# Routed experts and the six later stages in one block, with their downs taken token tile by token tile

**Profile.** The page is one execution under the profiler, slowest core; times in us unless marked ns, Lnnn a source line. Parts: engine busy times, 40 slices in busy tenths (PEclk is TensorE's granted clock), DMA queues, the critical chain, the costliest instruction groups (busy, mean ns, idle before and its releaser), DMA issues. The chain is left out here.

```text
span 394.4 us, 9200 instructions; the slowest of 8 cores (388.4 to 394.4 us)
## 1 busy us (share of the span) xinstructions
PE 359.4 (91%) x3256; PEld 269.2 (68%) x3256; DVE 243.5 (62%) x786; ACT 256.2 (65%) x597; POOL 157.0 (40%) x333
## 2 busy tenths in 40 slices
PE   3879899999999888899999899999897799999996
PEld 1656565665666554468798656799664468999996
DVE  5587587877788762429756387487776864422213
ACT  3387697887788776577775356623573478696562
POOL 7556566653652222628987451341212101000000
PEclk9989999999999999999999899999999999999999
DMA  4464646455565900285110469631500000000000
GB/s 114 112 166 113 152 122 171 142 139 144 175 163 129 271 10 2 40 169 208 48 35 2 101 167 286 266 80 40 216 2 2 2 2 2 2 2 1 8 2 7
DMA packets 39941, 37.60 MB, mean 95 GB/s; under 512 B 3749, under 2 KB 36952, under 8 KB 38872
## 3 DMA queue, kind: packets, MB, share of 16 engines
q1 hardware_dynamic: 39896, 37.01, 34.2%
HBM read 29.78 MB, written 7.21 MB: 94 GB/s over the span
## 5 line engine op out<-in xcount | busy, mean ns | idle before, releaser
L746 DVE TENSOR_REDUCE a_nmax<-bank 128x2 f32<-128x512 f32 x128 | 82.7, 687 | 27.2 <-PE bank L450 26.6
L677 ACT ACTIVATE a_probs<-bank 128x512 f32<-128x512 f32 x128 | 70.7, 607 | 13.6 <-PE bank L473 12.8
L473 PE MATMUL bank<-qs,ks 128*128 128x256 bf16 x256 | 49.7, 278 | 2.9 <-ACT qs L645 2.2
L450 PE MATMUL bank<-ks,qs 96*128 96x256 bf16 x256 | 50.1, 278 | 2.2 <-DMA ks<-a_k_dram 1.7
L2395 PE MATMUL bank<-xnT,expert_weights 128*128 128x128 f32 x384 | 47.1, 277 | 0.0
L2395 PEld LDWEIGHTS bank<-xnT,expert_weights 128*128 128x128 f32 x384 | 44.6, 192 | 0.3 <-issue 0.2
L1989 DVE TENSOR_REDUCE h_nmax<-bank 128x2 f32<-128x512 f32 (+1 forms) x48 | 29.1, 640 | 11.7 <-PE bank L1975 8.9
L487 PE MATMUL bank<-a_probs,vaug 128*32 128x256 f32 x512 | 34.3, 385 | 2.3 <-ACT a_probs L677 2.1
L473 PEld LDWEIGHTS bank<-qs,ks 128*128 128x128 bf16 x256 | 21.3, 98 | 18.6 <-issue 7.8
L1367 PE MATMUL bank<-xnT,expert_weights 128*128 128x256 f32 x132 | 31.0, 384 | 1.4 <-PEq L89 1.0
L2069 ACT ACTIVATE own_probs<-bank 128x512 f32<-128x512 f32 (+1 forms) x48 | 25.1, 561 | 7.8 <-PE bank L2058 7.1
(11 more groups left out here) (342 smaller groups left out, 755.2 us busy)
## 6 DMA issues: line engine op xcount, KB each, us to landing
expert_weights<-in_f_weights SPq DMA_DIRECT2D x8, 1024.0 KB, 11.7
expert_weights<-in_f_weights SPq DMA_DIRECT2D x8, 792.0 KB, 7.2
ks<-a_k_dram SPq DMA_DIRECT2D x32, 96.0 KB, 3.9
expert_weights<-in_f_weights SPq DMA_DIRECT2D x4, 768.0 KB, 14.1
qs<-a_q_dram SPq DMA_DIRECT2D x14, 192.0 KB, 3.3
a_k_dram<-a_parts SPq DMA_DIRECT2D x8, 192.0 KB, 2.2
a_q_dram<-a_parts SPq DMA_DIRECT2D x7, 192.0 KB, 2.2
ks<-a_k_dram SPq DMA_DIRECT2D x6, 192.0 KB, 3.2
```

The costliest lines, as they stand in the source:

```text
L450: i = pe.matmul(bank[:, t * S:(t + 1) * S], q[:, t * P:(t + 1) * P], k, start=True, stop=True)
L473: i = pe.matmul(bank[:, t * S:(t + 1) * S], k[:, t * P:(t + 1) * P], q, start=True, stop=True)
L677: act.activation(probs[:, h % (2 * QUARTER), :], c.psum[SCB[(H * b + h) % len(SCB)]][:, :], ACT.Exp, scale=SCALE).then_inc(exp_done, 1)
L746: dve.tensor_reduce(nmax[:, h // 8, :, h % 8], c.psum[MAXB[h % 2]][:, :].rearrange("p (t k) -> p t k", t=2), AXX, ALU.max, negate=True).th ...
```

**Starting point.**

| what | us |
|---|---|
| median of 3 runs | 397.92 (397.29 to 400.31) |
| the profiled execution's own time | 396.25 |
| its span, slowest core (all: 388.4 to 394.4) | 394.4 |
| TensorE busy | 359.4 (91%) |
| ScalarE busy | 256.2 (65%) |
| VectorE busy | 243.5 (62%) |
| GpSimd busy | 157.0 (40%) |
| f0 in the trace | 160.6 to 216.8 |
| a1 to f3 | 217.5 to 394.4 |

**Reference program.**

```python
w, idx = _gate(xf, wg)             # softmax, best 4 of 8 groups, best 4 of 32 experts
pos = (jnp.cumsum(oh, axis=0) * oh).sum(-1) - 1
keep = pos < cap                   # cap = int(1.25 * N * K / E)
...
h = jax.nn.silu(jnp.einsum('ecd,edh->ech', xe, w1)) * jnp.einsum('ecd,edh->ech', xe, w3)
out = jnp.einsum('ech,ehd->ecd', h, w2) * buf_w.reshape(E, cap, 1)
y = jnp.zeros((N + 1, DIM), x.dtype).at[buf_tok].add(out.reshape(E * cap, DIM))[:N]
z = jax.nn.silu(xf @ sw1) * (xf @ sw3) @ sw2
return (y + z).reshape(shape)
```

**Change tried.** The generic function for expert stages in a block of its own goes. A class `Routed` does f0 inside the block of a1 to f3, so one barrier less stands between them. A down is now an item of one token tile and two experts (the shared expert is the 17th item), tile 0's items first and then tile 1's. Items with even numbers go by ScalarE and GpSimd, the others by VectorE. The gated rows `hidden` are written over the up weights of their own expert, which are dead by then; routing tables lie in query buffers and in xn. Tile 0's opening of a1 stands among tile 1's downs. Warming matmuls at the seam are gone. Keys and values of a3, masks, routers and base terms stand elsewhere in the lists, and the lists of a1 to f3 are changed in many small places (cut here).

```diff
+class Routed:
+    UP_BANKS, DOWN_BANKS, LOGITS, COUNTS = (6, 7, 0, 1), (2, 3, 7, 5), 4, 5
+    ITEMS = E // 2 + 1
...
+        self.w = slab[:, 0:self.EXPERTS * 3 * P].rearrange("p (e h) -> p e h", e=self.EXPERTS)
+        self.hidden = self.w[:, :, 0:self.COLUMNS]
...
+    def members(self, k):
+        return (2 * k, 2 * k + 1) if k < self.E // 2 else (self.E,)
...
+    def on_vector(self, k):
+        return k % 2 == 1 or k == self.ITEMS - 1
...
+    def down(self, pe, t, k):
+        before = self.nth(t, k) - len(self.DOWN_BANKS)
+        if before >= 0:
+            self.wait_taken(pe, *divmod(before, self.ITEMS))
...
+        for j, e in enumerate(self.members(k)):
+            i = pe.matmul(self.down_bank(t, k)[:, j * D:(j + 1) * D], self.hidden[:, e, t * P:(t + 1) * P],
+                          self.w[:, e, 2 * P:3 * P], start=True, stop=True)
+        i.then_inc(self.down_ready, 1)
...
+    def weigh_down(self, act, t, k):
+        n = self.done(t, k)[1] - 1
...
+        at_least(act, self.summed, n - self.SCALED + 1)
+        for j, e in enumerate(self.members(k)):
+            i = act.activation(self.scaled_out[:, n % self.SCALED, j, :], self.down_bank(t, k)[:, j * D:(j + 1) * D], ACT.Copy,
+                               scale=self.W[:, t, e:e + 1])
+        i.then_inc(self.weighed, 1)
...
+    def pool_sum(self, pool, t, k):
+        n = self.done(t, k)[1] - 1
+        pool.wait_ge(self.weighed, n + 1)
...
+            i = pool.tensor_tensor(self.pooled[:, :, :], self.pooled[:, :, :], new, ALU.add)
+        i.then_inc(self.summed, 1)
...
     @block.tensor
     def _(pe):
-        keep_warm(c, pe, MAX1, HEAD_WARM)
+        f0.tensor_ups(pe)
+        f0.down(pe, 0, 0)
...
+        f0.down(pe, 1, 5)
+        f1.spread_base(pe)
+        f0.down(pe, 1, 6)
+        f0.down(pe, 1, 7)
+        f0.down(pe, 1, 8)
+        f0.down(pe, 1, 9)
         a1.turn(pe, 0)
+        f0.down(pe, 1, 10)
+        f0.down(pe, 1, 11)
         a1.query(pe, 0)
-        a1.turn(pe, 1)
-        a1.query(pe, 1)
+        f0.down(pe, 1, 12)
+        f0.down(pe, 1, 13)
+        f0.down(pe, 1, 14)
+        f0.down(pe, 1, 15)
         a1.place(pe, 0, 0)
+        f0.down(pe, 1, 16)
         a1.place(pe, 0, 1)
-        a1.place(pe, 1, 0)
         a1.max_scores(pe, 0, 0)
...
     @block.scalar
     def _(act):
+        f0.scalar_ups(act)
         act.activation(own.warm[:, 0:1], c.ones[:, 0:1], ACT.Exp)
+        f0.weigh_down(act, 0, 0)
+        f0.weigh_down(act, 0, 2)
...
     @block.gpsimd
     def _(pool):
         chain = Chain(pool, own.pool_own)
         chain(pool.memset(own.minus_half[:, :], -0.5))
-        a1.root(chain, pool, 0)
-        a1.root(chain, pool, 1)
         for h in own.halves:
             chain(pool.memset(h.nparts[:, :, :], 0.0))
             pool.memset(h.nparts[:, :, 0:1], 1.0).then_inc(own.parts_cleared, 1)
+        f0.gpsimd_ups(chain, pool)
+        keys2.gpsimd_masks(chain, pool)
+        f0.pool_sum(pool, 0, 0)
+        f0.pool_sum(pool, 0, 2)
+        f0.pool_sum(pool, 0, 4)
+        f0.pool_sum(pool, 0, 6)
+        f0.pool_sum(pool, 0, 8)
+        f1.make_router(pool)
+        f0.pool_sum(pool, 0, 10)
+        f0.pool_sum(pool, 0, 12)
+        f0.pool_sum(pool, 0, 14)
+        f0.pool_total(pool, 0)
+        f0.pool_sum(pool, 1, 0)
+        f0.pool_sum(pool, 1, 2)
+        a1.root(chain, pool, 0)
+        f0.pool_sum(pool, 1, 4)
         a1.add_bias(pool, 0)
...
```

More of the change, by code:

```diff
@@ L1090, in scalar_values, with gpsimd_masks @@
                        ACT.Copy).then_inc(self.v_copied, 1)
-    def gpsimd_masks(self, pool):
-        chain = self.chain = Chain(pool, self.own)
+    def gpsimd_masks(self, chain, pool):
         if self.key_mask:
@@ L1217, in experts @@
[L1217 to L1226, removed]
@@ L1254, in experts @@
[L1254 to L1258, removed]
@@ L1270, in experts @@
[L1270 to L1296, removed]
-            if during is not None:
-                during(sp)
-            if host is not None:
-                host.stack(sp)
@@ new lines, in mine @@
+        def mine(name):
+            return sem(f"{tag}_{name}")
+        self.w = slab[:, 0:self.EXPERTS * 3 * P].rearrange("p (e h) -> p e h", e=self.EXPERTS)
+        self.hidden = self.w[:, :, 0:self.COLUMNS]
+        width = self.SLOTS * self.COLUMNS
+        self.act_out, self.linear = (c.ctxT[:, self.COLUMNS + n * width:self.COLUMNS + (n + 1) * width]
+                                     .rearrange("p (s t) -> p s t", s=self.SLOTS) for n in range(2))
+        self.router, self.before = sb("router", [P, E]), sb("before", [P, TILES])
@@ new lines, in __init__ @@
+        self.parts = sb("parts", [P, OWN, 6])
+        self.upper, self.onesb = sb("upper", [P, P], BF16), sb("onesb", [P, P], BF16)
+        self.tmp, self.W = sb("tmp", [P, OWN, E]), sb("W", [P, OWN, E])
+        self.warm, self.spare, self.flag = sb("warm", [P, 1]), sb("spare", [P, 4]), sb("flag", [P, TILES])
+        self.scaled_out = sb("scaled_out", [P, self.SCALED, 2, D])
+        self.pooled, self.pooled_sum, self.sums = sb("pooled", [P, 2, D]), sb("pooled_sum", [P, OWN, D]), sb("sums", [P, OWN, D])
@@ new lines, in __init__, with take @@
+        first = c.qs[:, :, :, :].rearrange("p u g t -> p (u g t)").bitcast(F32)
+        second = c.xn[:, TILES // 2:TILES, :].rearrange("p t d -> p (t d)")
+        def take(area, start, shape):
+            return area[:, start:start + TILES * shape].rearrange("p (t e) -> p t e", t=TILES)
+        self.ranked, self.left = take(first, 0, E + 4), take(first, TILES * (E + 4), E + 4)
+        start = 2 * TILES * (E + 4)
+        self.granked, self.logits = take(first, start, GROUPS + 4), take(first, start + TILES * (GROUPS + 4), E)
@@ new lines, in __init__ @@
+        self.gsel = take(first, start + TILES * (GROUPS + 4 + E), GROUPS)
+        self.sel, self.eight = take(second, 0, E), take(second, TILES * E, 8)
+        self.gtmp = take(second, TILES * (E + 8), GROUPS)
+        self.selb = second[:, TILES * (E + 8 + GROUPS):TILES * (E + 8 + GROUPS) + TILES * E // 2].bitcast(BF16)\
+                          .rearrange("p (t e) -> p t e", t=TILES)
+        self.scoresT = c.xn[0:E, :, :].rearrange("e t d -> e (t d)")
+        self.small_in, self.measured, self.rooted = mine("small_in"), mine("measured"), mine("rooted")
@@ new lines, in __init__, with load, bank @@
+        self.down_ready, self.added = mine("down_ready"), mine("added")
+        self.weighed, self.summed, self.totalled = mine("weighed"), mine("summed"), mine("totalled")
+    def load(self, sp):
+        sp.dma_start(self.router[:, :], self.dram[f"{self.tag}_router"]).then_inc(self.small_in, 16)
+        sp.dma_start(self.before[:, :], self.dram["before"].rearrange("(a n) -> a n", a=1)
+                     .to_broadcast([P, TILES])).then_inc(self.small_in, 16)
+    def bank(self, n):
+        return self.c.psum[self.UP_BANKS[n % len(self.UP_BANKS)]]
@@ new lines, in tensor_ups, with turn, logits_of, turn_scores @@
+    def tensor_ups(self, pe):
+        c, E, per = self.c, self.E, self.PER
+        def turn(g):
+            at_least(pe, self.copied, g - 2)
+            if g == self.BESIDE:
+                pe.wait_ge(self.normed_beside, 1)
+            else:
+                pe.wait_ge(self.normed, min(g, 2))
+            for t in range(per):
+                i = pe.transpose(c.psum[self.TURNED[g]][:, t * P:(t + 1) * P], c.xn[:, per * g + t, :], c.ident[:, :])
+            i.then_inc(self.turned, 1)
+        def logits_of(g):
+            at_least(pe, self.copied, g)
+            at_least(pe, self.scores_copied, g - 1)
+            if g == 0:
+                pe.wait_ge(self.small_in, 16 * 2)
+            width = per * P
+            pe.matmul(c.psum[self.SCORES[g]][0:E, 0:width], self.router[:, :], c.xnT[:, g * width:(g + 1) * width], start=True,
+                      stop=True).then_inc(self.scored, 1)
+        def turn_scores():
+            pe.wait_ge(self.scores_copied, self.TURNS)
+            for t in range(TILES):
+                i = pe.transpose(c.psum[self.LOGITS][:, t * E:(t + 1) * E], self.scoresT[:, t * P:(t + 1) * P], c.ident[0:E, 0:E])
+            i.then_inc(self.logits_ready, 1)
+        def count_places():
+            pe.wait_ge(self.sel_ready, 1)
+            pe.wait_ge(self.tables_made, 2)
+            bank = c.psum[self.COUNTS]
+            pe.matmul(bank[:, 0:OWN * E], self.upper[:, :], self.selb[:, 0:OWN, :], start=True, stop=False)
+            for t in range(OWN - 1):
+                rest = OWN - 1 - t
+                pe.matmul(bank[:, (t + 1) * E:OWN * E], self.onesb[:, :],
+                          self.selb[:, t:t + 1, :].to_broadcast([P, rest, E]), start=False, stop=False)
+            for t in range(OWN, TILES):
+                i = pe.matmul(bank[:, 0:OWN * E], self.onesb[:, :], self.selb[:, t:t + 1, :].to_broadcast([P, OWN, E]),
+                              start=False, stop=(t == TILES - 1))
+            i.then_inc(self.counted, 1)
```

(205 more changed lines are left out.)

853 lines of the change are left out of this document (280 added, 573 removed).

**Effect.** New time over old: 1.0057, so slower.

The kernel after takes 400.46 us (median of 20, 398.23 to 433.78) beside 397.86 us for the kernel before: ratio 1.0057, with a 95% interval of 1.0037 to 1.0077. It is slower, by 0.6%, or 2.3 us (the two medians lie 2.6 us apart). The profiled execution took 400.5 us and its spans are 394.8 to 398.8 us. In the run of 433.78 us and in most timed runs of four of the experiments, cores were held at a lower clock (about 410 us for every kernel there, the one before too), so those kernels are judged by the stages of cores at full clock, and the ratio is given only where undisturbed runs gave one.

The account below looks back on a forecast made before the run. TensorE's order was taken to bound the kernel, interrupted by the seam between two blocks. 5 + 1.2 - 3 - 0.5 gave about 2.7 us off, so 395.2 us, between 391.5 and 398.5 us.

Parts of the forecast that it names:

- The stall in the routed experts' downs: In the downs, table load and masks ahead of ScalarE's and GpSimd's first steps cost 3 us, part filled by tile 0's opening.
- The reordered lists behind the seam: Behind the seam between the two blocks, the many small reorderings were counted as nothing.
- The gain at the seam: Between last expert down and next attention's first score, 10.8 us: about 5 us dead time goes, plus 1.2 us in the sum.
- a clock that no longer falls: In one window after the seam, granted clock 0.83: up to 1.7 us could come back if TensorE no longer pauses.
- 48 placing matmuls: In the seam, placing of queries counted as useful TensorE work: 0.094 us a matmul, 4.5 us in all.
- the table load: In the downs, the exp table load of 1.28 us comes ahead of ScalarE's first weighing.
- the masks of 2.4 us: In the downs, GpSimd makes the second attention's masks, 2.4 us, ahead of its first sum.
- a GpSimd with 0.17 us to spare: In the downs, a GpSimd sum takes 0.73 us per two items, 0.9 us of TensorE, leaving 0.17 us to catch up.
- The fills on GpSimd: Four fills ahead of GpSimd's first normalisation may cost 0.5 us more.
- The strongest way to the other side: GpSimd paces all downs; masks, load and insertions cost 7 us unfilled, clock falls in stalls: 399.5 us; no chance of its own.

**Why the prediction was wrong.**

The prediction was 395.2 us (391.5 to 398.5), a gain of 2.7 us; measured were 400.46 us and a loss of 2.3. Two steps failed. The stall in the routed experts' downs was put at 3 us, partly filled, and came to 4.1 with no filling. The reordered lists behind the seam were counted as nothing, and the stages there cost 4.4 us once work that was only moved is taken out (6.0, less 1.8 of tile 1's opening, and 0.2 for the base of f1's router, which had left for the downs). The gain at the seam was met.

**The main cause.** The downs of the routed experts (each expert's output matmuls) took 21.2 us instead of 15.1, because work for later stages was placed on GpSimd and ScalarE exactly where their sums and weighings free TensorE's banks. TensorE's waits there, 3.2 us of matmuls held back, fell to 1.7 with the masks taken out, to 0.5 with the exp table load and one router taken out as well, and to none with five short fills moved too (in an execution with slower ups). With the five mask operations alone taken out the kernel's ratio to the one before went from 1.0057 to 0.9989 (0.9964 to 1.0014); with all of these moved, to 0.9939 (0.9906 to 0.9972). So the change is a gain of 0.6% with these operations placed elsewhere, and a loss of 0.6% as it was made.

**What the seam would give back: met, in part by luck.** The prediction took 5 us of dead time in the 10.8 us between the last down and the first score, and 1.2 us from a clock that no longer falls. It reached the 5 us by two errors that nearly cancel. It counted 48 placing matmuls (4.5 us) in the seam, but the row that it read has 36, and the fourth dozen stands behind the first scores. The kernel before, on core 6, whose clock stayed full (start, duration in us):

```profile
220.34 2.17 PE L1942 MATMUL bank<-h_parts,place 128*96 128x128 bf16 x36
222.35 0.38 PE L1974 MATMUL bank<-a_maskq,identb 128*128 128x512 bf16 x1
...
223.22 0.83 PE L1942 MATMUL bank<-h_parts,place 128*96 128x128 bf16 x12
```

On core 7, whose clock fell, the 36 took 3.2 us, and turns and projections took 2.4 us where 1.5 were counted: 5.6 us of useful work instead of 6. At full clock the seam took 9.5 us before, 4.1 of them useful (2.0 placings, 2.1 turns and projections), and 0.7 to 0.8 after. Of these 8.8 us, 1.7 went into the downs and 1.8 into the rest of a1, so 5.3 us of dead time are gone. The fallen clock cost 1.1 to 1.6 us on five of eight cores, and after the change the windows behind the last down show 1.00.

**The stall in the downs: the mechanism was right, the size and the filling failed.** The prediction named the table load, the masks of 2.4 us ahead of the first sum, two buffers between ScalarE and GpSimd, and a GpSimd with 0.17 us to spare for every pair of items, and put 3 us on them, part of it filled by tile 0's opening. The stretch grew by 6.1 us. About 1.9 of these are the matmuls of tile 0's opening and of f1's base (turn 0.3, projection 0.7, first placing 0.7, base 0.2, from start to the next start), which is work moved and no filling. It could not fill: the two large stalls came in the first 7 us of the downs (TensorE's 1.65 and 1.05 us; a third of 0.53 us at 214.06), and the opening stands among tile 1's downs, 10 us and more behind the large ones. TensorE's list is fixed, so a wait early in it is not filled by work that is written late. The other 4.1 to 4.2 us are waits and a slower pace; with masks, table load and one router taken out, 2.8 us of them went away.

The Trainium skill says in "TensorE: Matmul & The Clock Gate", in the section "Architectural detail: the array is 16× 32×32, not 1× 128×128", that the queues of ScalarE, VectorE and GpSimd are strictly first in, first out. By that rule a sum can't pass the mask operations written ahead of it, and the trace agrees: the masks began at 205.22 us, and the first sum, whose input was ready from 205.9 us on, began at 207.85.

**The table load.** Foretold at 1.28 us, it did take that, and the step from ScalarE's last unit to its first weighing took 1.42 us. The Trainium skill puts a change of table at 2.66 us in "ScalarE: Activation LUTs", section "What ACT_TABLE_LOAD costs", about half of it a drain. This trace shows 1.42 us from the end of one activation at 203.84 to the start of the weighing at 205.26, and the measurement decides. Taken out alone it gave nothing (downs 21.1 to 21.2 us), since the masks held the next step; with the masks gone, table load and last router together were worth 0.9 us. The prediction counted both costs, where the masks hid that of the load.

**The fills on GpSimd: right, a little low.** Half a microsecond was foretold for four fills ahead of GpSimd's first normalisation; there are five, the ups grew by 0.8 us at full clock, and TensorE's wait of 0.8 us went with the fills moved.

**The rest of the lists: wrong to count as nothing, and the largest miss.** Behind the first score the stages took 6.0 us longer (24.6 + 49.5 + 88.7 before, 29.1 + 50.3 + 89.4 after). Of the 4.5 us in a1, TensorE was idle for 1.5: 0.8 more behind the silu table load, and 0.8 in waits for VectorE's row maxima at the first scores. It was busy for the other 3.0. About 1.8 of these are tile 1's opening (turn and projection 1.1, one dozen of placings 0.7; the other dozen stood there before too), which the prediction had left with TensorE, and 1.1 are the keys and values of a3, which had stood behind the first expert up. With masks, load and router out of the downs, 1.3 us of the 4.5 went away again, and the waits for row maxima fell to 0.2, so part of it was the same backlog handed on. From f1's first up to f2 the time grew by 0.8 us although those keys and values had left it. TensorE was idle for 3.5 us there instead of 2.8; the rest stays unexplained, and no run isolated it. Putting the lists behind f1 back as they were gave 0.5 to 0.7 us.

**The sum, by measured stages of full-clock cores:** ups +0.8, downs +6.0, seam -8.8, rest of a1 +4.5, f1 and a2 +0.8, f2 to the end +0.7, in all +4.0 us. In the prediction's terms, with moved work taken out, that is -5.3 for the dead time of the seam (it had -5), +4.1 for the stall (+3), +0.8 for the fills (+0.5) and +4.4 behind the first score (nothing). Beside a core of before whose clock fell in the seam (228.2) the whole is +2.4 us, and on the slowest core of each (core 7) +2.2. The median over all runs moved by 2.6.

The strongest way to the other side had been named as GpSimd becoming the pace of all downs, with 7 us and 399.5 us. The time came out near that. ScalarE did wait for GpSimd's sums for 6.2 us in all of the downs, and nothing was filled; but TensorE lost only 4.1 us by it, the rest came from the stages behind, and the clock did not fall there.

**What to carry to other kernels.**

When a barrier is removed and engines' lists are merged, look at what each helper engine does in the stretch where it frees TensorE's buffers: with 0.73 us of sum in every 0.9 us of TensorE there is no room there, and 2.6 us of masks cost 2.6 us of kernel, by its stages. Put such work where the trace shows that engine waiting, here in the first expert ups (the fills) or behind the downs (the masks). And a wait is only filled by work that stands at that place in TensorE's own list: count work moved as moved, not as filling. Where lists change behind the place that you study, price them too: here they cost as much as the stall.

**What the runs showed of the hardware that was not expected.**

In short windows the granted clock took three values, and it fell not only after pauses. In the run with the fills moved, core 4 had TensorE busy for all of both windows, and the clock still fell:

```profile
175.00:185.00 10.00, 10.00 (x55) 8.29 (x55) 6.36 (x36) 8.47 (x21) 4.84 (x12) 0.95 1.00 360
185.00:195.00 10.00, 10.00 (x40) 8.46 (x39) 9.72 (x75) 6.42 (x21) 9.59 (x14) 0.81 0.29 68
```

In windows of 1 us the clock of this core is 1.00 until 182 us, 0.81 in each window from 183 to 197, and 1.00 again from 198:

```profile
182.00:183.00 1.00, 1.00 (x6) 0.87 (x5) 0.96 (x12) 1.00 (x5) 1.00 (x2) 0.88 1.04 411
183.00:184.00 1.00, 1.00 (x6) 0.84 (x5) 0.96 (x8) 1.00 (x5) 1.00 (x2) 0.81 1.04 349
...
196.00:197.00 1.00, 1.00 (x5) 0.84 (x5) 0.96 (x3) 0.61 (x3) 1.00 (x3) 0.81 0.00 0
198.00:199.00 1.00, 1.00 (x6) 0.87 (x6) 0.32 (x1) 0.80 (x4) 1.00 (x3) 1.00 0.90 299
```

So 0.81 was held for 14 us here and is no mean of full and half clock; from 186 to 194 us all eight cores of that execution show it. No wait of TensorE is listed from 175 to 195 us on core 4. The seam of the kernel before shows another value: on core 7 its windows of 1 us from 222 to 225 us are at 0.50 (1.2 of 2.4 GHz), behind pauses of TensorE between 216 and 222 us:

```profile
216.00:217.00 1.00, 0.07 (x1) 0.00 (x0) 0.43 (x1) 0.00 (x0) 0.22 (x1) 1.00 0.00 0
...
223.00:224.00 1.00, 1.00 (x12) 1.00 (x11) 0.90 (x4) 0.00 (x0) 0.79 (x3) 0.50 0.33 77
```

Cores with the same program split there: the seam took 9.5 us on three of them and 10.6 to 11.1 us on five, for the same instructions.
